# Mixture of experts, last stage: experts one by one instead of by fours, three scatter-add tables to the end, two of them summed by GpSimd

**Trace summary.** How to read it: one execution, slowest core, us unless ns; L and a number is a source line. 1 busy time by engine, 2 the same in 40 slices (tenths; PEclk the granted TensorE clock), 3 DMA queues, 4 the chain that set the end, 5 groups by cost and what they waited for, 6 DMA issues and landing times.

```text
span 1131.7 us, 12866 instructions
## 1 busy us (share of the span) xinstructions
PE 818.5 (72%) x4582; PEld 492.2 (43%) x4582; DVE 701.4 (62%) x1450; ACT 373.7 (33%) x595; POOL 415.4 (37%) x506
## 2 busy tenths in 40 slices
PE   5165883897878968879699788796799559439720
PEld 2132332444434644444257435443487447328610
DVE  5296015587775478976864789666377795432227
ACT  2001851212762223037621320493214322224412
POOL 2000520111761312736712136465311553164744
PEclk9598997799989989999899899998899769658965
DMA  2595115000001310200113100011117100007865
GB/s 74 179 328 194 39 63 133 6 1 5 28 30 59 102 58 11 83 6 29 38 49 105 37 16 15 15 38 49 41 53 294 57 2 28 0 24 207 151 167 179
DMA packets 74663, 84.67 MB, mean 75 GB/s; under 512 B 15301, under 2 KB 59328, under 8 KB 74596
## 3 DMA queue, kind: packets, MB, share of 16 engines
q1 hardware_dynamic: 65544, 75.93, 21.3%
q0 software_dynamic: 8192, 6.74, 3.1%
q10 hardware_dynamic: 864, 1.18, 0.4%
HBM read 42.58 MB, written 42.40 MB: 75 GB/s over the span
## 4 chain that ended last, share of the span: by engine, by line
PE 37%; DVE 29%; POOL 9%; ACT 8%; DMA 7%; issue 6%; SPq 3%; ACTq 1%; POOLq 0%; DVEq 0%
DVE negmax L1105 12%; PE psum L592 7%; PE psum L727 5%; PE psum L602 4%; PE psum L627 3%; POOL probs L971 3%; PE psum L633 3%; DMA acc_d<-wck,bb 3%; ACT probs L856 3%; DVE stB L454 2%; PE psum L707 2%; DVE hB L470 2%; PE psum L614 2%; POOL rsB L954 2%; PE psum L1526 2%
## 5 line engine op out<-in xcount | busy, mean ns | idle before, releaser
L1105 DVE TENSOR_REDUCE negmax<-psum 128x2 f32<-128x256 f32 (+3 forms) x256 | 193.4, 816 | 27.6 <-PE psum L696 26.1
L971 POOL TENSOR_SCALAR_AFFINE_SELECT probs<-probs 128x256 f32<-128x256 f32 x256 | 144.5, 590 | 170.8 <-ACT probs L856 168.0
L856 ACT ACTIVATE probs<-psum 128x1024 f32<-128x1024 f32 x128 | 125.0, 1038 | 219.6 <-PE psum L707 218.9
L694 PE MATMUL psum<-kst,qst 128*128 128x128 bf16 (+3 forms) x512 | 119.0, 305 | 62.2 <-DMA qst<-probs 36.6
L727 PE MATMUL psum<-probs,vaug 128*32 128x512 f32 (+3 forms) x1024 | 87.1, 485 | 27.9 <-POOL probs L971 18.3
L694 PEld LDWEIGHTS psum<-kst,qst 128*128 128x128 bf16 x512 | 50.4, 99 | 124.0 <-issue 55.2
L696 PE MATMUL psum<-causal,identb 128*128 128x128 bf16 x512 | 99.2, 222 | 0.0
L707 PE MATMUL psum<-qst,kst 128*128 128x512 bf16 (+2 forms) x384 | 75.4, 328 | 22.7 <-ACT probs L856 14.9
L954 POOL TENSOR_TENSOR rsB<-veB,mhalf 128x4 f32<-128x4 f32 (+1 forms) x25 | 21.5, 861 | 186.2 <-DVE veB L465 186.2
L727 PEld LDWEIGHTS psum<-probs,vaug 128*32 128x32 f32 x1024 | 33.1, 119 | 80.3 <-issue 54.0
L707 PEld LDWEIGHTS psum<-qst,kst 128*128 128x128 bf16 x384 | 31.5, 102 | 67.9 <-ACT probs L856 26.3
(11 more groups left out here) (384 smaller groups left out, 1581.4 us busy)
## 6 DMA issues: line engine op xcount, KB each, us to landing
heads_d<-hout SPq DMA_DIRECT2D x32, 256.0 KB, 2.0
probs<-in_we SPq DMA_DIRECT2D x18, 384.0 KB, 6.3
acc_d<-x SPq DMA_DIRECT2D x3, 2176.0 KB, 16.7
qst<-probs SPq DMA_DIRECT2D x42, 128.0 KB
slots_d<-x SPq DMA_DIRECT2D x1, 3468.0 KB, 15.6
big<-slots_d SPq DMA_DIRECT2D x32, 96.4 KB, 3.3
kst<-probs SPq DMA_DIRECT2D x42, 64.0 KB
hA<-in_x SPq DMA_DIRECT2D x4, 512.0 KB, 4.7
```

The source lines that it names most:

```text
L694: pe.matmul(psum[:, to, 0:(i + 1) * P], qst[:, j, i * P:(i + 1) * P], kst[:, par, j // 2, 0:(i + 1) * P], start=True, stop=True)
L856: act.activation(probs[:, at + par, 0:OWN], pflat[:, 1024 * par:1024 * par + OWN], ACT.Exp, scale=SCALE).then_inc(*sc_exp.up(1))
L971: pool.affine_select(out=blocks, in_=blocks, compare_op=ALU.is_ge, fill=0.0, base=0, pattern=[[0, 2], [1, P]], channel_multiplier=-1).then ...
L1105: dve.tensor_reduce(negmax[:, i, 2 * j:2 * j + 2], psum[:, to:to + 2, 0:(i + 1) * P], AX.X, ALU.max, negate=True).then_inc(*mx_rd.up(1))
```

**Timings so far.**

- time before, median of 3 runs: 1128.25 us (1127.95 to 1130.05)
- profiled execution: its time, its span: 1133.48 us, 1131.7 us
- granted TensorE clock, mean of the span: 0.881 of full speed
- busy, share of the span: PE 72%, DVE 62%, ACT 33%, POOL 37%
- chain of waits, all of the span: PE 37%, DVE 29%, POOL 9%, ACT 8%, DMA 7%, issue 6%
- indirect scatter-add, line 2406: 32 of them, 45.4 us busy, 1418 ns mean, 4.7 us from issue to landing (median)

**Reference program.**

```python
pos = rank of the row within its expert; valid = pos < CAP            # E = 32, K = 6, CAP = 96
xb = zeros((E, CAP + 1, Hd)).at[eid, pos].set(h_rep)
g = einsum('ech,eih->eci', xb, w_gate)
u = einsum('ech,eih->eci', xb, w_up)
yb = einsum('eci,ehi->ech', silu(g) * u, w_down)
y = yb[eid, pos] * w_slot[:, None]
routed = y.reshape(-1, K, Hd).sum(axis=1)
x = x + layernorm(routed + shared)                                    # shared: a dense expert
```

**Modification.** TensorE and ScalarE now handle one expert at a time: gate and up of expert e, transpose of expert e + 2, down of expert e - 1. After expert 15 all others rotate over three tables. Table 2 is read back only after the last scatter-add, first of the three for each batch. The sum of tables 2 and 3 goes from VectorE, ahead of the batches, to GpSimd, between the batches' other work. Table 3 is read back as before.

```diff
-FOUR, THREE = 16, 24
+FOUR = 16
+        c_both = sem("c_both")
+        LEAD = 2
         def chain(e):
             if e < FOUR:
                 return e % NACC
-            return (e - FOUR) % 3 if e < THREE else e % 2
+            return (e - FOUR) % 3
...
-            sp.wait_ge(e_y, 20)
-            sp.wait_ge(e_put[2], 16 * puts(2, E))
-            for g in range(B):
-                landed(THREE - 1 + 2 * g)
-                read_back(2, g, c_early[g])
             sp.wait_ge(e_y, E)
-            for c in (0, 1):
+            for c in range(3):
                 sp.wait_ge(e_put[c], 16 * puts(c, E))
             for g in range(B):
+                read_back(2, g, c_early[g])
                 for c in (0, 1):
                     read_back(c, g, c_in[g])
...
-            transpose_rows(ALL[0])
-            for n, group in enumerate(ALL):
-                pe.wait_ge(e_in[n], 64)
-                for e in group:
-                    (gate and up of e)
-                if n + 1 < len(ALL):
-                    transpose_rows(ALL[n + 1])
-                for e in group:
-                    (down of e)
+            for e in range(LEAD):
+                transpose_rows(e)
+            for e in range(E):
+                gate_up(e)
+                if e + LEAD < E:
+                    transpose_rows(e + LEAD)
+                if e:
+                    down(e - 1)
+            down(E - 1)
...
-            copy_rows(ALL[0])
-            for n, group in enumerate(ALL):
-                (tanh of the group; copy_rows of the next; scale of the group)
+            for e in range(LEAD):
+                copy_rows(e)
+            for e in range(E):
+                act.wait_ge(e_gu, e + 1)
+                act.activation(the[:, e % AHEAD, :], ps[:, banks(e)[1], 0:CAP], ACT.Tanh, scale=0.5).then_inc(e_th, 1)
+                if e + LEAD < E:
+                    copy_rows(e + LEAD)
+                if e:
+                    scale_rows(e - 1)
+            scale_rows(E - 1)
...
-            for g in range(B):
-                dve.wait_ge(c_early[g], 32)
-                link(dve.tensor_tensor(acc[2][g], acc[2][g], acc[3][g], ALU.add))
             def sums(g):
                 dve.wait_ge(c_in[g], 32)
                 total = acc[0][g]
                 link(dve.tensor_tensor(total, total, acc[1][g], ALU.add))
+                dve.wait_ge(c_both, g + 1)
                 link(dve.tensor_tensor(total, total, acc[2][g], ALU.add))
...
+            def both(g):
+                pool.wait_ge(c_early[g], 32)
+                pool.tensor_tensor(acc[2][g], acc[2][g], acc[3][g], ALU.add).then_inc(c_both, 1)
+            def deviation(g):
+                pool.wait_ge(c_var, g + 1)
+                pool.tensor_tensor(rs[:, batch(g)], ve[:, batch(g)], mh, ALU.pow).then_inc(c_rs, 1)
+            def residual(h):
+                pool.wait_ge(c_norm, h + 1)
+                pool.tensor_tensor(acc[1][h], acc[1][h], x6[h][:], ALU.add).then_inc(c_done[0], 1)
+            both(0)
+            both(1)
+            deviation(0)
+            both(2)
+            deviation(1)
+            both(3)
+            pool.wait_ge(x6_in, 16 * (B - 1))
+            residual(0)
+            deviation(2)
+            deviation(3)
+            residual(2)
```

More of the change, by code:

```diff
@@ L2284, in _ @@
         def _(pe):
-            def transpose_rows(group):
-                for e in group:
-                    pe.wait_ge(x_in[e % AHEAD], 16 * (e // AHEAD + 1))
-                    if e >= WIDE:
-                        pe.wait_ge(e_xTs, e + 1 - WIDE)
-                    for k in range(NC):
-                        ins = pe.transpose(ps[:, banks(e)[0], k * CAP:(k + 1) * CAP], xs[:, e % AHEAD, k * P:(k + 1) * P],
-                                           ident[0:CAP, 0:CAP])
-                    ins.then_inc(e_xt, 1)
@@ L2296, in _, with transpose_rows @@
-            transpose_rows(ALL[0])
-            for n, group in enumerate(ALL):
-                pe.wait_ge(e_in[n], 64)
-                for e in group:
[L2300 to L2307, removed]
-                if n + 1 < len(ALL):
-                    transpose_rows(ALL[n + 1])
[L2310 to L2313, removed]
+            def transpose_rows(e):
+                pe.wait_ge(x_in[e % AHEAD], 16 * (e // AHEAD + 1))
+                if e >= WIDE:
+                    pe.wait_ge(e_xTs, e + 1 - WIDE)
+                for k in range(NC):
+                    ins = pe.transpose(ps[:, banks(e)[0], k * CAP:(k + 1) * CAP], xs[:, e % AHEAD, k * P:(k + 1) * P],
+                                       ident[0:CAP, 0:CAP])
+                ins.then_inc(e_xt, 1)
@@ new lines, in gate_up @@
+            def gate_up(e):
+                if e % 4 == 0:
+                    pe.wait_ge(e_in[e // 4], 64)
+                pe.wait_ge(e_ys, e + 1 + AHEAD - WIDE)
+                pe.wait_ge(e_xTs, e + 1)
+                for up in range(2):
+                    for k in range(NC):
+                        at = (2 * k + up) * EI
+                        ins = pe.matmul(ps[:, banks(e)[1], up * CAP:(up + 1) * CAP], we[e % NSLOT][:, at:at + EI],
+                                        xT[:, e % AHEAD, k * CAP:(k + 1) * CAP], start=(k == 0), stop=(k == NC - 1))
+                ins.then_inc(e_gu, 1)
@@ new lines, in down @@
+            def down(e):
+                pe.wait_ge(e_hid, e + 1)
+                pe.matmul(ps[0:CAP, banks(e)[1], 2 * EI:2 * EI + C], hid[:, e % AHEAD, :], we[e % NSLOT][:, NC * 2 * EI:],
+                          start=True, stop=True).then_inc(e_y, 1)
+            for e in range(LEAD):
[6 more added lines that the diff above has]
+                    down(e - 1)
@@ L2318, in _, with copy_rows, scale_rows @@
             act.sem_inc(ye_free, AHEAD)
[L2320 to L2323, removed]
-            copy_rows(ALL[0])
-            for n, group in enumerate(ALL):
[L2327 to L2337, removed]
+            def copy_rows(e):
+                act.wait_ge(e_xt, e + 1)
+                act.activation(xT[:, e % AHEAD, :], ps[:, banks(e)[0], 0:NC * CAP], ACT.Copy).then_inc(e_xTs, 1)
+            def scale_rows(e):
+                act.wait_ge(e_y, e + 1)
+                act.wait_ge(w_in[e % AHEAD], 16 * (e // AHEAD + 1))
+                act.wait_ge(ye_free, e + 1)
+                act.activation(ye[:, e % AHEAD, :], ps[0:CAP, banks(e)[1], 2 * EI:2 * EI + C], ACT.Copy,
+                               scale=wt[:, e % AHEAD:e % AHEAD + 1]).then_inc(e_ys, 1)
+            for e in range(LEAD):
[8 more added lines that the diff above has]
+            scale_rows(E - 1)
             for g in range(B):
```

**Estimate beforehand.** The prediction took the last scatter-adds, not arithmetic, to bound the stage. Gains of 4.4 us (three tables) and 2.5 us (earlier stream), 6.9 together, less 2.1 us cost gave -4.8, so 1123.4 us, 8 in 10 between 1118.5 and 1128.5.

**Outcome.** New time over old: 0.9946, so faster.

| | before | after |
|---|---|---|
| median, 10 runs each, taken in turn | 1129.24 us (1126.78 to 1133.64) | 1121.8 us (1120.84 to 1125.43) |
| ratio, 95% interval | | 0.9946, 0.9921 to 0.9972 |
| profiled execution: time, span | 1133.48, 1131.7 us | 1124.12, 1122.4 us |

By the ratio, which is estimated over the single runs, the kernel is faster by 0.54%, 6.1 us of 1129.24, with an interval from 3.2 to 8.9 us; the two medians are 7.4 us apart, inside that interval.

What follows compares the result with a forecast made beforehand.

Steps and rivals of the forecast that it cites:

- a gain of 6.9 us up to the last landing: Scatter-add stretch: last landing 4.4 us earlier from three tables to the end, plus stream starting 2.5 us sooner.
- a cost of 2.1 us behind it: From last landing to end: 1.5 us for a later first batch plus 0.6 us for GpSimd's sum not hidden.
- the two gains: Scatter-add stretch: 4.4 us from three tables to the end and 2.5 us from an earlier stream, added up.
- Start of the stream: First scatter-add: expert 0 no longer waits for three others' gate products, so the stream starts 2 to 3 us earlier, say 2.5.
- The pace of the last ones: From the seventeenth scatter-add: fifteen intervals of 2.04 us, then 4.7 us to land, ending at 1094.0, 4.4 us earlier.
- The longer tail: After the last landing: four 512 KB read-backs of 1.5 us join; only the first batch is later, by 1.5 us.
- Three reads per batch keep up with VectorE: Read-backs behind the last landing: three reads take 4.6 us per batch, just matching VectorE's 4.6 us.
- GpSimd's sums: Tail: GpSimd's sum, 2.4 us, should hide behind reads and VectorE's first addition; 0.6 us allowed for what does not.
- The way to slower: Whole stage: stream no sooner, landings grow under three scatter-adds, reads and GpSimd's sums add about 4 us: 1132 us; slower 0.08.

**Why the prediction held, and which of its terms were off.**

The prediction was 1123.4 us with a range of 1118.5 to 1128.5, from a gain of 6.9 us up to the last landing and a cost of 2.1 us behind it. Measured were 1121.8 us, with 9.6 gained and 4.0 lost in the traces: -5.6 us instead of -4.8. Mechanism and direction were right; the gain forecast was 2.7 us too small and the cost 1.9, and these errors partly cancelled: that the sum came within 0.8 us was luck in part.

**The main cause** of the faster time is that the scatter-adds end 9.6 us sooner after the stage's start, 74.29 us instead of 83.87. Most of it goes with the tables: with three tables to the end and the late read-back, but experts by fours, they end 6.5 us sooner. With the order of experts changed alone they end 1.8 us sooner. Some 1.3 us come only with both; single traces of one program differ by up to 0.6 us there, so this size is rough. Less what the tail costs, the stage is shorter by 2.5, 1.8 and, with both, 5.6 us. By the clock neither part alone can be told from the kernel before: 1126.8 and 1127.8 us against 1129.0, with intervals that include no change.

Where both are needed is the twenty-fifth scatter-add. From the start of the twenty-fourth to its own start 2.59 us passed by fours on three tables, where it waited for its expert, and 4.13 us one by one on two tables, where it waited for the landing of the scatter-add ahead on its table; with both changes it was 1.71 us. My prediction added the two gains as if they were independent, and didn't see this. From there to the last landing the time fell from 22.60 to 16.45 us: 0.5 with the order of experts, 3.4 with the late read-back and 2.25 with the third table.

**Start of the stream.** I expected 2.5 us from starting the first scatter-add sooner, carried to the end. The start moved by 2.8 us, but at the seventeenth 1.6 were left: in between the kernel after has four gaps of 0.8 to 1.4 us, three where slot indices and one where the expert was waited for, and the kernel before two. With the order changed alone, 1.8 us reached the last landing. This term was too large by itself.

**The pace of the last ones.** This is the term that was mis-sized: 6.9 us predicted up to the last landing, 9.6 measured. From the seventeenth on I counted fifteen intervals of 2.04 us, and 4.7 us for the last landing. The fifteen took 1.89 us each (28.30 us in all), 2.4 us less together: 1.95 up to the twenty-fourth, 1.83 behind it, and GpSimd's own 1.72 in the last five. The 2.04 had been read in a stretch in which table 3 was being read back. From the last start to the last landing 3.5 us passed, 1.2 less than forecast; 4.7 was the median of all 32, and in the kernel before the last one had needed 3.6 too, which its trace showed. I had counted the moved read-back as a cost only. With experts one by one on two tables for the last eight, and only the read-back and the sums moved to the end, those eight took 18.7 us instead of 22.1, and scatter-adds to one table followed each other every 4.1 to 4.5 us instead of 5.2 to 5.9.

**The longer tail.** The first batch came 1.4 us later, 7.07 us after the release instead of 5.63, for 1.5 predicted. Three reads per batch keep up with VectorE, as forecast: it stood idle between no two batches.

**GpSimd's sums.** I allowed 0.6 us; VectorE's four batches took 2.5 us longer, 20.8 instead of 18.3, and 2.2 of them are one addition. The sums themselves, 2.3 to 3.1 us, stay hidden. But they push GpSimd's residual addition of batch 0 later, to 0.05 us ahead of VectorE's first addition of the last batch, which then takes 3.3 us instead of 1.2. With that one GpSimd addition moved behind the power of batch 2, VectorE's addition took 1.2 us again, and the stretch from the last landing to the end 35.1 us instead of 37.2; the median time, 1121.8 us as before that move, is too coarse to show 2 us. Two engines' costs were added as if they could always overlap.

**The way to slower** that I named, longer landings under three scatter-adds, didn't come: landings became shorter. The 4.1 to 4.5 us instead of 5.2 to 5.9 above go with the read-backs of table 2, or with VectorE's sums, which moved with them; these two were not separated.

**What to carry to other kernels.**

When serialized transfers set the end, look at what else uses the memory beside them: moving a read behind them can pay although it then stands on the path. Here the late read of a fourth of the data, with the sums it brought, lost 4.0 us behind the last landing; with two tables kept it won only 2.8 us ahead of it, so it paid only together with the third table that it made possible. Gains at one and the same wait need not add: ask which limit is next when the first is gone, and test each half alone. And place a second engine's long two-input addition where the first engine is busy with one-input work; the order of two instructions 0.05 us apart was worth 2 us in the trace.

**What the runs showed of the hardware.**

A VectorE addition that GpSimd held up is shown as busy, 3.37 us against 1.21 in three traces, not as idle with a releaser; only its length beside its neighbours gives it away. The same holds for GpSimd: its power of 128x4 elements took 1.01 us alone and 1.9 to 2.0 beside a VectorE addition.

The scatter-add of 96 rows of 1 KB landed in 3.3 or 3.4 us in the last stretch of the kernel after, and in 5.2 to 5.4 us in the kernel before, beside 512 KB read-backs of other tables. The Trainium skill, page "DMA: Bandwidth & Descriptors", section "Latency and other measured facts", states that the latency of HBM grows under load; no run here shows whether that or the waiting in queues makes the difference of about 1.9 us.

The stage started between 1005.66 and 1016.43 us in six profiled executions of kernels that are the same up to there. That spread is larger than the change's effect, so times within one stage, counted from its own start, told more of the single steps than the medians of ten runs.
